# The first half of image 0's residual, moved ahead of four spectra loads

**Trace summary.** The page is one execution under the profiler, slowest core; times in us unless marked ns, Lnnn a source line. Parts: engine busy times, 40 slices in busy tenths (PEclk is TensorE's granted clock), DMA queues, the critical chain, the costliest instruction groups (busy, mean ns, idle before and its releaser), DMA issues.

```text
span 342.1 us, 8869 instructions; the slowest of 8 cores (330.0 to 342.1 us)
## 1 busy us (share of the span) xinstructions
PE 288.3 (84%) x3858; PEld 206.9 (60%) x3858; DVE 167.1 (49%) x293; ACT 176.9 (52%) x329; POOL 21.2 (6%) x37
## 2 busy tenths in 40 slices
PE   0989869675639868999999988989999999979794
PEld 0957647454637858865577634667865586535573
DVE  1946413212006657725357279925803383557633
ACT  1457545121225938646686754724856694354421
POOL 4000001113000140000000000000040000000000
PEclk9999989989678989989999999989999999999989
DMA  6999998996899289714540461925155422200026
GB/s 160 276 361 327 332 333 300 335 251 167 277 241 296 65 171 193 255 28 118 127 105 6 119 132 33 187 49 148 35 138 126 115 58 64 62 2 0 2 76 170
DMA packets 28310, 53.38 MB, mean 156 GB/s; under 512 B 4072, under 2 KB 18536, under 8 KB 25192
## 3 DMA queue, kind: packets, MB, share of 16 engines
q1 hardware_dynamic: 27440, 52.26, 56.5%
q10 hardware_dynamic: 576, 0.30, 0.4%
q0 software_dynamic: 256, 0.26, 0.3%
HBM read 32.49 MB, written 5.24 MB: 110 GB/s over the span
## 4 chain that ended last, share of the span: by engine, by line
PE 64%; DMA 13%; ACT 10%; DVE 5%; issue 3%; SPq 2%; POOL 0%; ACTq 0%; DVEq 0%; POOLq 0%
PE bank L765 26%; DMA Wm<-in_mix_w 8%; PE bank L755 7%; PE bank L861 6%; PE bank L724 6%; PE bank L668 4%; PE bank L826 4%; PE bank L848 3%; PE bank L681 2%; ACT xk L1116 2%; PE bank L709 2%; PE bank L835 2%; DMA xt<-in_x_by_row 2%; ACT tmp L1168 1%; DMA spectra<-ys 1%
## 5 line engine op out<-in xcount | busy, mean ns | idle before, releaser
L765 PE MATMUL bank<-xk,T 128*64 128x256 f32 x768 | 96.0, 403 | 1.7 <-ACT xk L1116 1.1
L765 PEld LDWEIGHTS bank<-xk,T 128*64 128x64 f32 x768 | 57.9, 138 | 40.3 <-issue 10.0
L1152 ACT ACTIVATE qks<-bank 64x512 f32<-64x512 f32 x64 | 37.9, 592 | 31.5 <-PE bank L765 31.1
L1421 DVE TENSOR_TENSOR qks<-qks 128x512 f32<-128x512 f32 x32 | 20.5, 688 | 42.8 <-DMA qks<-qks 42.7
L755 PE MATMUL bank<-w,xs 96*128 96x48 f16 x1088 | 33.4, 183 | 3.0 <-ACT xk L1116 1.1
L755 PEld LDWEIGHTS bank<-w,xs 96*128 96x128 f16 x1088 | 30.8, 96 | 7.5 <-issue 2.9
L1413 DVE COPY xk<-bank 128x480 f32<-128x480 f32 (+1 forms) x52 | 30.1, 623 | 10.6 <-PE bank L755 10.4
L1116 ACT ACTIVATE xk<-bank 128x480 f32<-128x480 f32 x60 | 32.0, 573 | 3.7 <-PE bank L755 3.0
L1357 DVE SCALAR_TENSOR_TENSOR x<-bank,x 128x512 f32<-128x512 f32 x16 | 11.1, 692 | 28.6 <-PE bank L724 28.4
L939 PE MATMUL bank<-Wm,bd 128*32 128x128 f32 x512 | 17.9, 287 | 7.8 <-issue 4.7
L668 PE MATMUL bank<-fh_sb,xt 128*128 128x128 f32 x128 | 17.7, 306 | 8.0 <-DMA xt<-in_x_by_row 7.8
(11 more groups left out here) (106 smaller groups left out, 359.3 us busy)
## 6 DMA issues: line engine op xcount, KB each, us to landing
Wm<-in_mix_w SPq DMA_DIRECT2D x16, 1024.0 KB, 27.4
xt<-in_x_by_row SPq DMA_DIRECT2D x8, 512.0 KB, 12.4
x<-in_x SPq DMA_DIRECT2D x4, 1024.0 KB, 15.7
qks<-qks SPq DMA_DIRECT2D x64, 64.0 KB, 2.0
qks<-qks SPq DMA_DIRECT2D x32, 128.0 KB, 2.3
out_y<-x SPq DMA_DIRECT2D x32, 128.0 KB, 2.2
xs<-xh SPq DMA_DIRECT2D x12, 272.0 KB, 6.0
basis<-in_basis SPq DMA_DIRECT2D x4, 784.0 KB
```

The lines of the kernel that those rows point to most:

```text
L765: last = nc.tensor.matmul(bank[to][64 * e:64 * e + 64, i * NP:(i + 1) * NP], T[:, g * GC + ch, t, :], xk[:, ch, :, t:t + PB].rearrange("p ...
L1152: last = nc.scalar.activation(dst[e][u % RING][64 * e:64 * e + 64], bank[4 + ty][64 * e:64 * e + 64, :], ACT.Copy)
L1421: last = nc.vector.tensor_tensor(KS[e][u % RING], QQ[e][u % RING], KS[e][u % RING], ALU.mult)
```

**Old kernel.**

| what | value |
|---|---|
| median of 3 runs | 343.33 us (343.05 to 358.64) |
| profiled execution: its time | 343.91 us |
| its span, on its slowest core (core 5) | 342.1 us |
| spans of the eight cores | 330.0 to 342.1 us |
| TensorE matmuls busy | 288.3 us, 84% of the span |
| VectorE, ScalarE busy | 49%, 52% of the span |
| HBM read, written | 32.49 MB, 5.24 MB |

**Reference program.**

```python
def _L0_conv_ref(x, w1_re, w1_im, w2_re, w2_im):
    x_ft = jnp.fft.rfft2(x, axes=(-2, -1))
    top = jnp.einsum('bixy,ioxy->boxy', x_ft[:, :, :M1, :M2], w1)
    bot = jnp.einsum('bixy,ioxy->boxy', x_ft[:, :, -M1:, :M2], w2)
    out_ft = out_ft.at[:, :, :M1, :M2].set(top)
    out_ft = out_ft.at[:, :, -M1:, :M2].set(bot)
    return jnp.fft.irfft2(out_ft, s=(H, W), axes=(-2, -1)).astype(jnp.float32)
...
x = x + _L0_conv_ref(_gn(x), ...)          # x here is the residual of this text
x = x + _L1_conv_ref(_gn(x), ...)
```

**Patch.** SyncE waits until the stores of chunks 0 and 1 have landed, asks for the first half of image 0's residual, and only then for the four loads of `Y`. The second half stays behind them. The helper takes the half as an argument; nothing else is altered.

```diff
-        def sp_x(sp, i):
-            for h in range(X_HALVES):
-                part = slice(PIX // X_HALVES * h, PIX // X_HALVES * (h + 1))
-                sp.dma_start(x1[i][:, part], x[i][:, part]).then_inc(x1_in[i][h], 16)
-        def sp_spectra_chunk(sp, n):
+        def sp_x(sp, i, h):
+            part = slice(PIX // X_HALVES * h, PIX // X_HALVES * (h + 1))
+            sp.dma_start(x1[i][:, part], x[i][:, part]).then_inc(x1_in[i][h], 16)
+        def spectra_stored(sp, n):
             sp.wait_ge(y_out[n], len(STORES_SP[n]) * 16)
             sp.wait_ge(y_out_pool[n], len(STORES_POOL) * 16)
+        def sp_spectra_chunk(sp, n):
+            spectra_stored(sp, n)
             if n == CHUNKS - 1:
                 sp.wait_ge(y_out_act, len(STORES_ACT) * 16)
...
+            for n in range(CHUNKS // 2):
+                spectra_stored(sp, n)
+            sp_x(sp, 0, 0)
             for n in range(CHUNKS):
                 sp_spectra_chunk(sp, n)
-            sp_x(sp, 0)
+            for h in range(1, X_HALVES):
+                sp_x(sp, 0, h)
             sp.wait_ge(mixed, 2 * CHUNKS)
             for n in range(1, 4):
                 load_basis(sp, n)
             sp.wait_ge(joined, 2 * CHUNKS)
-            sp_x(sp, 1)
+            for h in range(X_HALVES):
+                sp_x(sp, 1, h)
             sp_spectra(sp, 1)
```

**Estimate beforehand.** The slowest core was taken as bound by transfers (last spectra store, fourth load of Y), then by TensorE's row transform. Terms +0.75 - 0.3, about +0.4 us on 343.3, gave 343.7 us, between 340.0 and 346.5.

**After the run.** Change in run time: +1.0%.

| | before | after |
|---|---|---|
| median time | 343.25 us (4 runs) | 348.19 us (345.5 to 349.95, 4 runs) |
| ratio after to before | | 1.0102, 95% interval 1.0052 to 1.0153 |
| spans of the cores in the profiled execution | 330.0 to 342.1 us, median 339.4 | 340.9 to 346.1 us, median 343.75 |

The kernel is about 1% slower. The quotient of the two medians, 1.0144, lies inside the interval of the ratio. In the rows PE is TensorE, DVE is VectorE, and SPq and ACTq are SyncE and ScalarE at work on requests for transfers.

The account below looks back on a forecast made before the run.

Parts of the forecast that it names:

- The path: Image 0, slowest core: last spectra store, fourth load of Y, then TensorE's row transform bound; the moved residual is not waited for.
- the last load of Y lands 0.5 to 1 us later: Loads of Y before the row transform: sharing engines with the moved half delays the last one; counted as +0.75 us.
- free room: From 80 to 88 us, DMA engines 62% then 37% busy, so that stretch has room for the moved 1.05 MB.
- 344 GB/s: DMA rate from 88 us before the change; at it the moved half was to need 3.0 us.
- three loads of Y queue behind the half: Transfers ahead of the row transform: three loads of Y queue behind the half, a possible cost through a later Y.
- The second term that failed: TensorE's 4.08 us stop inside the row transform may shorten a little with 1.05 MB less behind Y; counted as 0.3 us.
- guess that the stop is an instruction fetch held up by transfers: Row transform: the 4.08 us stop, shown without releaser, may be an instruction fetch held up by the transfers behind Y.
- The upper end of the range, 346.5 us: Whole kernel: slowest time of the predicted range; slower by over 2% was given a chance of 0.04.

**Why the prediction was wrong.**

It forecast 343.7 us, between 340.0 and 346.5; measured were 348.19 us, at a ratio of 1.0102 (1.0052 to 1.0153).

**The main cause.** TensorE's transform of image 0 along its rows cannot start before all four loads of mixed spectra (Y, 128 KB each) have landed, and the moved megabyte of the residual (the half) goes through the DMA engines while those loads are asked for and waited for. The time from the issue of the fourth load to the first row matmul grew from 3.1 to 6.9 us in the median of the eight cores; because that load was issued 0.7 us earlier, the row transform started 2.35 us later. With the change's two new waits for stores alone, and the half back in its old place behind Y, this time was 3.55 us and the kernel at 1.0012 of before. With half as many bytes ahead of Y it was 4.85 us.

**The path: right.** The prediction named the last load of Y and then TensorE's row transform as what bounds the stage, and the residual as not waited for. After the change TensorE's 6.7 us of idle time ahead of the rows still end with that load, and the first addition to the residual is still released by the column transform.

**The step that failed: "the last load of Y lands 0.5 to 1 us later, because most of the half's 3.0 us fall into the 4.11 us plus 5.08 us that the stores and the last load take anyway".** It was counted as 0.75 us; the row transform, which that load releases, started 2.35 us later. Counted from the load's issue it was 3.8 us, more than the half's whole 3.0 us, so little of the half fell into time that passes anyway. A share of the DMA engines of 62% and 37% was read as free room. But the chain there is made of short loads that are waited for: they landed in 4.1 us in the median on the slowest core before, where 128 KB at 344 GB/s would need 0.4 us (an estimate). With the half among them the share rose to 92% and 99%, and they landed in about 7.2 us. Nor did the half reach 344 GB/s: while it moved alone, from 82 to 84 us on the slowest core, the rate was 274 GB/s.

The prediction also said that three loads of Y queue behind the half. In the code all four do, and the packets show it: Y's first moves at 84.7 us on that core, the half's at 81.4. But the one queue is not what makes the loss: when the half was sent through ScalarE's queue at about the same moment, the time was 6.6 us and the kernel 1.0094 of before. The two queues share the engines, so the bytes count and not the queue.

**The second term that failed: the stop of TensorE inside the row transform, 4.08 us on the slowest core, "may shorten a little", counted as 0.3 us.** Its guess that the stop is an instruction fetch held up by transfers holds. TensorE resumes 1.3 to 1.7 us after a packet of the instruction queue has landed, in all 58 stops on record, and with the loads behind image 0's residual (three of `basis`, 784 KB each, and image 1's residual) held back the stop fell from 4.6 us to nothing on six cores of eight. The direction was wrong: it grew from 3.1 to 4.6 us in the median. Moving a megabyte out from behind Y did not thin the traffic that the fetch meets; it brought the loads of basis, which move at a lower rate, forward to where the fetch is made. With basis put behind image 1's residual the stop was 3.0 us although the half stayed ahead of Y; in the kernel before with basis put ahead of the residual it was 4.3 us although nothing stood ahead of Y. Which load is in flight thus sets the length; why the fetch waits longer among those of basis stays open. The Trainium skill ("Runtime: NRT & Kernel Launch", "Instruction fetch mechanics") says that instructions come in blocks of 16 KiB through a DMA queue of the sequencer's own and that the cost is mostly hidden. The trace agrees on the block and the queue, with one packet of 16 KB. Here the fetch was not hidden but cost 3.0 to 4.6 us in the median wherever bulk loads were in flight, and the measurement decides.

**The sum.** Forecast: +0.75 - 0.3, or +0.4 us. Measured: +2.35 for the start of the rows, +1.5 for the stop, and +3.3 for the start of the column transform (each the difference of two medians of eight cores, so they need not add up). The cores end 4.35 us later in the median. The remaining 1 us, lost between the first column matmul and the end, was not isolated, and the slowest core of a run scatters by more than that. The upper end of the range, 346.5 us, was worked out from no term: no way was named by which the change would cost more than 1 us.

**What stays open.** The share of the stop in the time of the whole kernel. Lengthening it by 1.2 us in the kernel before went with a ratio of 1.0049 (1.0005 to 1.0094), but there the residual also came late for the first addition on some cores. Shortening it by 1.6 us in the changed kernel did not lower the time (1.0169, with a wide interval of 1.0102 to 1.0237). Removing it on six cores of the changed kernel gave 1.0046 (1.0009 to 1.0082), while image 1's spectra came later; this interval overlaps the change's own.

**What to carry to other kernels.**

A DMA share well under one in front of a wait is not free room when the chain there consists of short loads that are waited for: what is put among them is added to their landing, by its bytes, and another queue does not keep it away. Before moving a bulk load forward, ask what it will meet at the new place and also what moves up into the place that it leaves. A stop of TensorE with no releaser, in the middle of one group of matmuls, is worth a look at the instruction queue in the same microseconds.

**What the runs showed of the hardware that was not expected.**

- A second hardware queue gave no protection: Y waited 6.6 us with the half in ScalarE's queue and 6.9 us with it in its own (3.1 us with no half ahead).
- An instruction fetch of one packet of 16 KB stopped TensorE for 2.1 to 5.2 us on single cores while the DMA engines were full, and the length of the stop depends on which transfer fills them: 3.0 us in the median among the residual loads (307 to 356 GB/s on one core), 4.3 to 4.6 us among those of basis (217 to 262 GB/s), none on six of eight cores with the engines nearly idle. TensorE resumed 1.3 to 1.7 us after the packet had landed.
